# Left taps of a convolution moved to ScalarE and GpSimd for 18 more steps of a feed-forward stage

## The chip, the cores and the metric

The kernel runs on all 8 cores of one Trainium2 chip, each with its own part of the input. The metric is the device time in microseconds of the slowest core. Every core has a tensor engine (TensorE, PE in the profile), a vector engine (VectorE, DVE), a scalar engine (ScalarE, ACT), a third elementwise engine (GpSimd, POOL) and a queue that only issues transfers (SyncE, SP). They run side by side and in their own program order, and wait for one another by semaphores.

## What is computed

One layer: a gated recurrent block with a layer norm, then a feed-forward block with ternary weights, activations quantized to 8 bits, and a convolution of three taps along the tokens between its two matrix products. The change touches the convolution.

```python
def _L0_ffn_ref(x, w1, conv_w, conv_b, w2):
    h = bit_linear(x, w1)                                     # 1024 -> 4096 channels
    h = depthwise_conv1d(h.transpose(0, 2, 1), conv_w, conv_b)  # 3 taps per channel
    h = h.transpose(0, 2, 1)
    h = jax.nn.silu(h)
    return bit_linear(h, w2)                                  # 4096 -> 1024 channels

x = _layernorm(x + _L0_attn_ref(x, ...), axis=-1)
x = _layernorm(x + _L0_ffn_ref(x, L0_ffn_w1, L0_ffn_conv_w, L0_ffn_conv_b, L0_ffn_w2), axis=-1)
```

## The kernel before

Every core computes 2048 tokens. Stage B (the recurrent block) lasts until about 646 us of the span; the change leaves it alone. Stage C is the feed-forward block. It works on `NG` = 8 groups of `GW` = 256 tokens. A group has `NP` = 16 steps, and a step handles two blocks of 128 hidden channels. Steps are counted through: step n is step p = n mod 16 of group L = n div 16. The queue of each engine is written out by one loop over steps (`pe_stage_c`, `dve_stage_c`, `act_stage_c`, `pool_stage_c`), and what one iteration emits is the order in which the engine executes it.

What happens to step n:
- TensorE, `pe_m1` (L818): 16 matmuls into `ps_m1`, of which there are two, so step n waits for the eviction of step n-2.
- VectorE, `dve_evict` (L1163): scales both blocks out of `ps_m1` into `hpre`, of which there are two. The eviction of step n waits for the right taps of step n-2, and for ScalarE's reads of that buffer.
- ScalarE, `act_tap` (L1483): centre tap and bias, two activations into `sc_a` (two buffers). For some steps (`act_left(n)`) two more activations (L1493) write the left tap alone into `t_left` (two buffers).
- The left tap is added in one of two ways. Without `act_left`, VectorE does it in `dve_conv` with two fused multiply-adds (L1142). With `act_left`, GpSimd does it in `pool_left` with one add `sc_a` + `t_left` (L1660), and VectorE waits for it.
- VectorE, the second half of `dve_conv` (L1150): the right tap, two fused multiply-adds. In VectorE's order they stand one iteration later, behind the eviction of step n+1.
- ScalarE, `act_silu` (L1504): Silu into the ring `hact`, one iteration later too, behind the taps of step n+1.

Beside that, VectorE takes the maximum of four steps at a time (`dve_max`, L1204, iterations 5, 9, 13, 17, ...; in the last of a group also L1209), from step 20 on it makes the quantization factors and quantizes the group before (`dve_mx`, `dve_quant`), and ScalarE casts the result for the second product (`act_cast`). The second product (`pe_m2`, L799) begins in iteration 27 (`M2_STEP`); until then TensorE has only the first.

In iterations 0 to 32 the last three tiles (14, 15, 16) of the recurrent block's layer norm are finished between these instructions, in pieces that begin at iterations 0, 9 and 18. On VectorE: statistics (L1024, L1027) in iteration 1 of a tile, L1035 in 2, L1042 in 3, a reduction (L1049) in 7, a reciprocal (L1054) in 8. On ScalarE: square (L1381) in 5, absolute value (L1387) in 6, L1394 and a store issued behind it in 8, L1404 in 9, rounding (L1412) in 10, `qT` (L1420) with a store in 14. On GpSimd: the add of `beta` to `xtm` (L1588) in 0, and small instructions on one column in 2, 4, 6, 7 and 8. In `pool_stage_c` the left add of a step stands ahead of the pieces of the same iteration.

Of the kernel before, what the change touches and what calls it, by code (L numbers as in the profile page):

```python
# [44 lines left out]
NP = 16  # L45
# [15 lines left out]

def act_left(n):

    return n >= NP and n % NP not in (0, 2, 3, 4)


def acts_before(n):

    return sum(act_left(k) for k in range(n))
# [95 lines left out]
def build_nc():  # L165
# [966 lines left out]
    def dve_conv(v, n):  # L1132
        p = n % NP
        if act_left(n):
            v.wait_ge(left_g, acts_before(n) + 1)
        else:
            v.wait_ge(conv_a, 2 * n + 2)
            for i in range(2):
                m = 2 * p + i
                h = hpre[n % 2][:, i * HW:(i + 1) * HW]  # L1140
                sa = sc_a[n % 2][:, i * GW:(i + 1) * GW]
                v.scalar_tensor_tensor(sa, h[:, 0:GW], s_cw[:, m:m + 1], sa, OP.mult, OP.add  # L1142
                                       ).then_inc(conv_c, 1)
        for i in range(2):
            m = 2 * p + i
            h = hpre[n % 2][:, i * HW:(i + 1) * HW]
            sa = sc_a[n % 2][:, i * GW:(i + 1) * GW]
            if not act_left(n):
                v.wait_ge(conv_c, 2 * (n - acts_before(n)) + i + 1)
            v.scalar_tensor_tensor(sa, h[:, 2:2 + GW], s_cw[:, 64 + m:65 + m], sa, OP.mult,  # L1150
                                   OP.add).then_inc(conv_d, 1)
# [709 lines left out]
```

## Time and profile before

| | us |
|---|---|
| median of 3 runs (lowest, highest) | 1182.44 (1180.70, 1183.32) |
| the profiled execution | 1181.81 |
| its span on core 3, the slowest | 1179.7 |
| spans of all cores | 1172.9 to 1179.7 |
| busy on core 3: TensorE | 1096.8 (93%) |
| VectorE | 753.8 (64%) |
| ScalarE | 783.6 (66%) |
| GpSimd | 328.9 (28%) |

The busy shares are means over stages with different limits. The chain of work that ended last lies 76% on TensorE, 6% on VectorE and 5% on ScalarE. A line of the timeline tells when an instruction started, how long it took and, in brackets, how long its engine had been idle and what ended that. On one engine an instruction can start a little before its predecessor ends.

### The profile page before, as it was taken

To read this page: it belongs to the slowest core of one execution; us is meant where nothing else is said; L and a number is where in the kernel's file an instruction comes from. 1 tells how busy PE (TensorE), PEld (TensorE's weight loads), DVE (VectorE), ACT (ScalarE), POOL (GpSimd) and SP (SyncE) were. 2 spreads that over 40 slices of the span, in tenths; PEclk is the share of its full clock that TensorE was granted. 3 is DMA by queue.
4 is the path that set the end of the run, shared out by engine and by line. 5 is a ranking of instruction groups with operands and counts; after the bars stand their busy time and mean duration, and the time that the engine had idled before them with its cause. 6 is when DMAs were issued, how large, how long until landed. Compare 5 with 4: busy or idle time off the path is not lost.

```text
span 1179.7 us, 25825 instructions; the slowest of 8 cores (1172.9 to 1179.7 us)
## 1 busy us (share of the span) xinstructions
PE 1096.8 (93%) x8638; PEld 848.0 (72%) x8638; DVE 753.8 (64%) x1240; ACT 783.6 (66%) x1289; POOL 328.9 (28%) x459
## 2 busy tenths in 40 slices
PE   5987999999999999999999776799999999999987
PEld 4446888989889888888888654566666666666643
DVE  4327744252544747567572899798888888888851
ACT  4237628677682766757563666979797979797932
POOL 0024012121121535445351112324242424242411
PEclk9999999999999999999999988899999999999999
DMA  8668767878671787867658521011212121211011
GB/s 236 201 212 256 219 187 239 255 218 289 199 250 40 210 252 207 253 183 257 188 173 259 158 55 37 30 35 37 63 37 64 37 73 35 73 38 38 37 54 72
DMA packets 85442, 169.72 MB, mean 144 GB/s; under 512 B 31812, under 2 KB 48871, under 8 KB 85312
## 3 DMA queue, kind: packets, MB, share of 16 engines
q1 hardware_dynamic: 77664, 146.60, 41.4%
q10 hardware_dynamic: 7648, 21.47, 5.2%
q8 instruction: 71, 1.16, 0.4%
q14 instruction: 59, 0.48, 0.2%
HBM read 138.41 MB, written 29.64 MB: 142 GB/s over the span
## 4 chain that ended last, share of the span: by engine, by line
PE 76%; DVE 6%; issue 6%; ACT 5%; DMA 3%; SPq 1%; POOL 1%; DVEq 0%; ACTq 0%; POOLq 0%
PE ps_o L799 17%; PE ps_m L818 14%; PE ps_a L736 11%; PE ps_a L738 11%; PE ps_a L737 11%; PE ps_a L705 2%; PE ps_a L706 2%; PE ps_a L707 2%; DMA stream<-w1t_f 1%; PE ps_tr L612 1%; DVE sc_a L1150 1%; PE ps_tr L590 1%; DVE sc_a L1142 1%; PE ps_tr L680 1%; DMA w1q_hbm<-tb 1%
## 5 line engine op out<-in xcount | busy, mean ns | idle before, releaser
L818 PE MATMUL ps_m<-r1qg,w1q 128*128 128x258 bf16 x2048 | 255.2, 279 | 27.2 <-DVE hpre L1163 27.0
L818 PEld LDWEIGHTS ps_m<-r1qg,w1q 128*128 128x128 fp8e4 x2048 | 202.8, 100 | 80.5 <-issue 31.8
L799 PE MATMUL ps_o<-w2q,hq_b 128*128 128x512 fp8e4 x1024 | 241.4, 382 | 5.9 <-DVE o_t L1221 4.6
L1483 ACT ACTIVATE sc_a<-hpre,s_convb,s_cw 128x256 f32<-128x256 f32 x256 | 139.7, 593 | 69.6 <-DVE hpre L1163 63.5
L799 PEld LDWEIGHTS ps_o<-w2q,hq_b 128*128 128x128 bf16 x1024 | 100.4, 98 | 108.3 <-issue 11.7
L1660 POOL TENSOR_TENSOR sc_a<-sc_a,t_left 128x512 f32<-128x512 f32 x84 | 107.0, 1274 | 228.5 <-ACT t_left L1493 228.5
L1150 DVE SCALAR_TENSOR_TENSOR sc_a<-hpre,s_cw,sc_a 128x256 f32<-128x256 f32 x256 | 114.2, 487 | 30.0 <-POOL sc_a L1660 28.8
L736 PE MATMUL ps_a<-X_hi,Wout_hi 128*128 128x256 bf16 (+1 forms) x448 | 122.0, 272 | 3.3 <-DVE X_lo L1114 3.3
L737 PE MATMUL ps_a<-X_lo,Win_hi 128*128 128x256 bf16 (+1 forms) x448 | 122.0, 272 | 0.0
L737 PE MATMUL ps_a<-X_lo,Wout_hi 128*128 128x256 bf16 (+1 forms) x448 | 122.0, 272 | 0.0
L736 PE MATMUL ps_a<-pB_h,WD_hi 128*128 128x256 bf16 (+1 forms) x448 | 122.0, 272 | 0.0
L737 PE MATMUL ps_a<-pB_l,WD_hi 128*128 128x256 bf16 (+1 forms) x448 | 122.0, 272 | 0.0
L736 PE MATMUL ps_a<-X_hi,Win_hi 128*128 128x256 bf16 (+1 forms) x448 | 121.9, 272 | 0.0
L738 PE MATMUL ps_a<-X_hi,Win_lo 128*128 128x256 bf16 (+1 forms) x448 | 121.7, 272 | 0.0
L738 PE MATMUL ps_a<-X_hi,Wout_lo 128*128 128x256 bf16 (+1 forms) x448 | 121.6, 272 | 0.0
L738 PE MATMUL ps_a<-pB_h,WD_lo 128*128 128x256 bf16 (+1 forms) x448 | 121.6, 271 | 0.0
L1163 DVE SCALAR_TENSOR_TENSOR hpre<-ps_m,dqs 128x516 f32<-128x516 f32 x128 | 88.4, 691 | 32.0 <-PE ps_m L818 28.0
L1504 ACT ACTIVATE hact<-sc_a 128x512 f32<-128x512 f32 x128 | 84.9, 663 | 23.7 <-DVE sc_a L1150 23.6
L1643 POOL CAST tb<-tk 128x1024 fp8e4<-128x1024 int16 x64 | 75.1, 1174 | 91.0 <-DVE tk L1064 59.8
L1121 DVE SCALAR_TENSOR_TENSOR zS<-ps_a,s_boutc,zS 128x256 f32<-128x256 f32 (+1 forms) x64 | 30.3, 483 | 97.9 <-PE ps_a L738 88.7
L1459 ACT ACTIVATE pB_h<-zS 128x256 bf16<-128x256 f32 (+1 forms) x64 | 26.7, 417 | 87.6 <-DVE zS L1103 86.4
L1191 DVE TENSOR_TENSOR hq_i<-hact,ps_s 128x1024 int16<-128x1024 f32 x64 | 77.6, 1214 | 3.1 <-PE ps_s L853 1.9
(183 smaller groups left out, 2147.2 us busy)
## 6 DMA issues: line engine op xcount, KB each, us to landing
stream<-w1t_f SPq DMA_DIRECT2D x64, 512.0 KB, 6.6
stream<-w2t_f SPq DMA_DIRECT2D x64, 512.0 KB, 4.9
stream<-xo_fm SPq DMA_DIRECT2D x16, 520.0 KB, 6.2
stream<-xq_fm SPq DMA_DIRECT2D x16, 520.0 KB, 5.4
xtm<-x_tm ACTq DMA_DIRECT2D x16, 512.0 KB
r_hbm<-ab ACTq DMA_DIRECT2D x16, 512.0 KB
o_t<-r_hbm SPq DMA_DIRECT2D x16, 512.0 KB, 3.3
out_tm<-o_t SPq DMA_DIRECT2D x15, 512.0 KB, 2.7
```

Source lines behind the costliest of these rows:

```text
L736: pe.matmul(od, W_hi[ph][:, wc:wc + 128], mh, start=(k == 0), stop=False)
L737: pe.matmul(od, W_hi[ph][:, wc:wc + 128], ml, start=False, stop=False)
L738: mm = pe.matmul(od, W_lo[ph][:, wc:wc + 128], mh, start=False, stop=(k == 7 and ph != 1))
L799: mm = pe.matmul(ps_o[:, nh * 512:(nh + 1) * 512], hq_b[g % 2][:, c * GW + si * 128:c * GW + si * 128 + 128], w2q[:, c * H + nh * 512:c * ...
L818: mm = pe.matmul(ps_m1[n % 2][:, i * 512:i * 512 + HW], w1q[:, c * DH + m * 128:c * DH + m * 128 + 128], r1qg[L % 2][:, c * RQW + 1:c * RQ ...
L1150: v.scalar_tensor_tensor(sa, h[:, 2:2 + GW], s_cw[:, 64 + m:65 + m], sa, OP.mult, OP.add).then_inc(conv_d, 1)
L1163: v.scalar_tensor_tensor(hpre[n % 2][:].rearrange("p (c t) -> p c t", c=2), ps_m1[n % 2][:].rearrange("p (c t) -> p c t", c=2)[:, :, 0:HW] ...
L1191: v.tensor_tensor(hq_i[J % 2][:].rearrange("p (n i t) -> p n i t", n=2, i=2), hact[:, c0:c0 + 1024].rearrange("p (n t i) -> p n i t", n=2, ...
L1483: a.activation(sc_a[n % 2][:, i * GW:(i + 1) * GW], hpre[n % 2][:, i * HW + 1:i * HW + 1 + GW], AF.Identity, bias=s_convb[:, m:m + 1], sca ...
L1504: a.activation(hact[:, c0:c0 + 2 * GW].rearrange("p (t i) -> p i t", i=2), sc_a[n % 2][:].rearrange("p (i t) -> p i t", i=2), AF.Silu).the ...
L1643: gp.tensor_copy(tb[k % 4][:], tk[k % 2][:], saturate=False).then_inc(t2_cast, 1)
L1660: gp.tensor_tensor(sc_a[n % 2][:], sc_a[n % 2][:], t_left[k % 2][:], op=OP.add).then_inc(left_g, 1)
```

## The change

`act_left(n)` decides which steps take the path through ScalarE and GpSimd. It now holds for steps 2 to 16 and 18 to 20 too (step 17 had it already), which are 18 more. For each of them VectorE's two L1142 instructions go, ScalarE gets two L1493 activations and GpSimd one L1660 add. `acts_before(n)`, which counts the steps of that kind for the semaphores and picks the buffer of `t_left`, follows by itself. Steps 0 and 1 and steps 21 and later stay as they are.

```diff
 def act_left(n):
 
-    return n >= NP and n % NP not in (0, 2, 3, 4)
+    return n >= 2 and (n < NP + 5 or n % NP not in (0, 2, 3, 4))
```

## Rows read from the trace of the kernel before

**Rows 1.** Lines grouped by form, 647 to 749 us: names, count; busy, mean ns; idle, releasers
```profile
L818 PE MATMUL ps_m<-r1qg,w1q 128*128 128x258 bf16 x448 | 59.9, 294 | 21.9 <-DVE hpre L1163 21.7
...
L1483 ACT ACTIVATE sc_a<-hpre,s_convb,s_cw 128x256 f32<-128x256 f32 x52 | 28.4, 593 | 24.4 <-DVE hpre L1163 23.2 <-ACT ab L1394 0.6 <-ACT qT L1420 0.6
...
L1142 DVE SCALAR_TENSOR_TENSOR sc_a<-hpre,s_cw,sc_a 128x256 f32<-128x256 f32 x40 | 19.2, 522 | 1.4 <-ACT sc_a L1483 1.4
...
L1204 DVE TENSOR_REDUCE rmax<-hact 128x256 f32<-128x2048 f32 x6 | 13.7, 2276 | 0.0
...
L1024 DVE BATCH_NORM_STATS2 bst<-ps_tr 128x6 f32<-128x512 f32 x4 | 2.6, 684 | 0.0
...
L1404 ACT ACTIVATE t_s<-ab,s_rnd,lc 128x1024 f32<-128x1024 f32 x2 | 2.4, 1220 | 0.0
L1049 DVE TENSOR_REDUCE lc<-ab 128x1 f32<-128x1024 f32 x2 | 2.4, 1217 | 0.0
...
L1381 ACT ACTIVATE ab<-t_s,lc 128x1024 f32<-128x1024 f32 x2 | 2.2, 1125 | 0.0
...
L1420 ACT ACTIVATE qT<-ps_tr 128x1024 bf16<-128x1024 f32 x2 | 2.0, 997 | 0.0
```

**Rows 2.** Timeline of VectorE, steps 3 to 5: start us, duration us, instruction, idle before
```profile
659.49 0.69 DVE L1163 SCALAR_TENSOR_TENSOR hpre<-ps_m,dqs 128x516 f32<-128x516 f32 x1
...
661.67 1.28 DVE L1042 SCALAR_TENSOR_TENSOR t_s<-t_s,lc,xtm 128x1024 f32<-128x1024 f32 x1
...
662.88 0.69 DVE L1163 SCALAR_TENSOR_TENSOR hpre<-ps_m,dqs 128x516 f32<-128x516 f32 x1
663.49 0.87 DVE L1142 SCALAR_TENSOR_TENSOR sc_a<-hpre,s_cw,sc_a 128x256 f32<-128x256 f32 x2
664.27 0.88 DVE L1150 SCALAR_TENSOR_TENSOR sc_a<-hpre,s_cw,sc_a 128x256 f32<-128x256 f32 x2
665.26 0.70 DVE L1163 SCALAR_TENSOR_TENSOR hpre<-ps_m,dqs 128x516 f32<-128x516 f32 x1
```

**Rows 3.** Timeline of TensorE, from the restart on, two first-layer groups of 16 matmuls
```profile
749.30 3.60 PE L818 MATMUL ps_m<-r1qg,w1q 128*128 128x258 bf16 x16 [5.34 <-DVE hpre L1163]
...
759.19 1.94 PE L818 MATMUL ps_m<-r1qg,w1q 128*128 128x258 bf16 x16
```

**Rows 4.** Timeline of VectorE, eviction of step 22 and its right taps
```profile
731.61 0.68 DVE L1163 SCALAR_TENSOR_TENSOR hpre<-ps_m,dqs 128x516 f32<-128x516 f32 x1
...
735.84 0.88 DVE L1150 SCALAR_TENSOR_TENSOR sc_a<-hpre,s_cw,sc_a 128x256 f32<-128x256 f32 x2 [1.03 <-POOL sc_a L1660]
```

**Rows 5.** Timeline of ScalarE, taps of steps 2 and 22, Silu of step 21, taps of step 23
```profile
656.95 1.09 ACT L1483 ACTIVATE sc_a<-hpre,s_convb,s_cw 128x256 f32<-128x256 f32 x2 [0.36 <-DVE hpre L1163]
...
732.43 1.09 ACT L1483 ACTIVATE sc_a<-hpre,s_convb,s_cw 128x256 f32<-128x256 f32 x2 [3.12 <-DVE hpre L1163]
...
734.23 0.65 ACT L1504 ACTIVATE hact<-sc_a 128x512 f32<-128x512 f32 x1
734.98 1.09 ACT L1483 ACTIVATE sc_a<-hpre,s_convb,s_cw 128x256 f32<-128x256 f32 x2
```

**Rows 6.** Timeline of GpSimd, the second xtm add, step 22's left add
```profile
677.98 2.36 POOL L1588 TENSOR_TENSOR xtm<-xtm,s_betb 128x1024 f32<-128x1024 f32 x1
...
734.47 1.27 POOL L1660 TENSOR_TENSOR sc_a<-sc_a,t_left 128x512 f32<-128x512 f32 x1 [4.30 <-ACT t_left L1493]
```

**Rows 7.** Timeline of VectorE, the two pairs of taps that were held
```profile
678.34 2.68 DVE L1142 SCALAR_TENSOR_TENSOR sc_a<-hpre,s_cw,sc_a 128x256 f32<-128x256 f32 x2
...
714.50 2.80 DVE L1150 SCALAR_TENSOR_TENSOR sc_a<-hpre,s_cw,sc_a 128x256 f32<-128x256 f32 x2
```

**Rows 8.** Timeline of VectorE in the attention, two instructions
```profile
405.38 1.28 DVE L1042 SCALAR_TENSOR_TENSOR t_s<-t_s,lc,xtm 128x1024 f32<-128x1024 f32 x1
...
406.58 1.25 DVE L1114 TENSOR_TENSOR X_lo<-yf,X_hi 128x256 bf16<-128x256 f32 x1
```

**Rows 9.** Timeline of GpSimd at the same place
```profile
405.66 1.90 POOL L1643 CAST tb<-tk 128x1024 fp8e4<-128x1024 int16 x1 [1.43 <-DVE tk L1064]
```


## The prediction

> **What bounds the kernel now.** The page comes first: core 3 ends last with a span of 1179.7 us, and the profiled execution took 1181.81 us, so 2.1 us lie around the span. The change touches steps 2 to 16 and 18 to 20 of the feed-forward stage. The grouped lines of 647 to 749 us show who is late there: TensorE's first matmul of a step waits 21.7 us for the eviction `hpre` (L1163), and ScalarE's taps wait 23.2 us for the same instruction [rows 1]. In the timeline an ordinary step of VectorE has no gap: eviction at 662.88, left taps (L1142) at 663.49, right taps (L1150) at 664.27, next eviction at 665.26 [rows 2]. From this follow 0.61 us for an eviction, 0.79 for a pair of taps, and 0.98 for a pair with an eviction right behind it, which waits until the pair has written: 2.38 us a step. TensorE needs 1.8 us for a step's 16 matmuls. So VectorE is the bound, until TensorE takes over at 749.30 with the matmuls of step 28: from there on a step is the first layer's and the second layer's matmuls together, and it no longer waits for an eviction at each [rows 3]. What the changed steps gain or lose arrives at 749.30 and is carried to the end as it is.
>
> **What it removes.** 18 steps lose their two L1142 taps on VectorE: 18 x 0.79 = 14.2 us of the busy engine, 36 instructions of 0.48 us (the mean of 0.522 in [rows 1] holds one stalled instance). That would be the whole gain if VectorE stayed the bound.
>
> **What it adds.** Two more activations a step on ScalarE and an add on GpSimd between ScalarE and VectorE. All durations of that path are in the trace, since step 22 already runs so. ScalarE starts its taps 0.82 to 0.85 us after the eviction (731.61 to 732.43 [rows 4, 5]), the four activations take 1.80 us until the Silu at 734.23, and the next taps follow at 734.98, 0.75 later, as they wait for that Silu [rows 5]. GpSimd's add starts at 734.47, 2.04 us after the taps began, and VectorE's right taps at 735.84, 3.41 after them [rows 4, 6]. I write E(n), T(n), D(n) for the starts of eviction, taps and right taps of step n. VectorE's order is E(n), D(n-1), extras, E(n+1); ScalarE's is T(n), Silu(n-1), extras. Then for a step on the new path: T(n) is the later of E(n)+0.84 and the end of ScalarE's list; D(n) the later of T(n)+3.41 and E(n+1)+0.61; E(n+2) is D(n)+0.98, or D(n)+0.79 plus the extras. With two buffers this is a ring: 0.84+3.41+0.98 = 5.23 us for two steps, 2.62 a step, against 2.38 now; ScalarE alone needs 1.80+0.75 = 2.55. An ordinary step gets slower by 0.24, and now waits for VectorE's extras and for ScalarE's, which were hidden before.
>
> The extras are the last three tiles of the attention's epilogue and the maxima. From the means, each less the 0.08 to 0.1 us by which the next instruction starts early: on VectorE a maximum 2.20, statistics with aggregation 1.63, L1035 and L1042 1.2 each (661.67 to 662.88 [rows 2]), the reduction 1.13; on ScalarE square 1.12 (with its accumulator read), absolute value and rounding 1.03 to 1.04, L1394 and L1404 1.13 each, qT 0.9; L1394 and qT cost 0.6 more each, as a DMA is issued behind each before the taps ([rows 1], the last two waits of L1483).
>
> **The walk.** I went through the steps with these rules; each start is the latest of the named ones. Steps 0 and 1, E(3) = 659.49 and T(2) = 656.95 stay [rows 2, 5]. D(2) = 656.95+3.41 = 660.36. L1042 of tile 14 now has to wait for two small GpSimd instructions that stand behind the add, which gives E(4) = 662.59, E(5) = 664.87, ahead of the 665.26 of [rows 2]. Then: D(4) 666.84, maximum, E(6) 669.83, T(6) 670.67, D(5) 670.44, E(7) 671.42; ScalarE's square and absolute value hold T(7) to 674.07, so D(6) = T(6)+3.41 = 674.08, reduction, E(8) 676.00, T(8) 676.84, D(7) = T(7)+3.41 = 677.48, E(9) 678.47. L1394 with its DMA holds T(9) to 680.97; D(8) 680.25, maximum, E(10) 683.24, T(10) 684.47 (L1404), D(9) = T(9)+3.41 = 684.38.
>
> **The shared port.** Here GpSimd's 2.36 us add `xtm` (L1588) starts. Now it starts at 677.98 without idle time before it, and an L1142 issued at 678.34 ends only 0.28 us behind it (pair 2.68 instead of 0.88 us) [rows 6, 7]. The pair at 714.50 is held in the same way. An operation of VectorE with two SBUF inputs and GpSimd's adds exclude each other, and the later one waits. This holds both ways and by turns: at 405.38 VectorE's L1042 has the port, GpSimd's cast of 405.66 waits for it (1.90 us), and VectorE's next one at 406.58, issued before L1042 ended, waits for that cast (1.25 us, where such a one alone takes about 0.4) [rows 8, 9]. The Trainium skill says so too: "SBUF — State Buffer", section "Who interferes with whom", has the pair as an exclusive lock for whole instructions that goes by issue order, and two SBUF inputs on VectorE as enough to need it. By that rule, which speaks against this change, the sum is the one below; without it the first rival's sum would hold. The trace agrees with it, at 678.34 and at 405.66. On the new path VectorE's right taps are released by the left add of their own step, so they always arrive as the `xtm` add behind it starts. At step 9 the left add starts at T(9)+2.04 = 683.01 and ends 1.27 later, so `xtm` add from 684.24 to 686.60; first D(9) instruction until 686.88; left add of step 10, ready at 686.51, takes the next turn until 688.0; the second D(9) instruction follows, and VectorE goes on at 688.2. Before, this place cost one wait of 1.8 us; now 2.0+1.0.
>
> On from there: E(11) = 688.2+1.63 = 689.83, T(11) 690.67, D(10) 690.44, L1035, E(12) 692.43; ScalarE's dqs copy gives T(12) 693.31, D(11) 694.08, L1042 at 694.97 (GpSimd's small ones again), E(13) 696.18. L1042 blocks the left add of step 12 for 0.75, D(12) 697.47, maximum, E(14) 700.46, D(13) 701.07, E(15) 702.05; Silu, square and qT with its DMA hold T(15) to 706.35, absolute value T(16) to 709.75; D(15) 709.76, reduction, E(17) 711.68, T(17) 712.52, D(16) = T(16)+3.41 = 713.16, last maximum with its combination and reciprocal 3.07, E(18) 717.02, D(17) 717.63, E(19) 718.61 (the old stall at 714.50 is gone here). T(18) 717.86, T(19) 721.36; `xtm` add 721.13 to 723.49, D(18) = 721.27 and blocked by turns as before until 725.1. E(20) 726.79, E(21) 730.66 with the row maxima 1.27 and L1035, T(21) 731.50, maximum 732.06, L1042 at 734.26 and blocked 0.36 by the left add of step 21, E(22) = 735.83, T(22) = 736.67.
>
> Now T(22) is 732.43 [rows 5]: a loss of 4.2 us. Steps 22 to 28 keep their instructions, and their chain is ScalarE's from T(22) to T(24), then D(24), a maximum, E(26) and TensorE at 749.30, so the 4.2 us pass through. TensorE's own new idle time costs nothing until then: at the clock of 1.2 GHz, at which its 16 matmuls take 3.60 us [rows 3], they still fit into the 4.8 us and more between every second eviction of my walk. The execution shown gives 1181.81+4.2 = 1186.0; the median of the runs shown is 1182.44, 0.6 above it, so I predict 1186.6.
>
> **Bounds of the unknown.** Who gets the port when three instructions want it is shown by one row only. If VectorE's second tap goes ahead of the waiting left add, each of the two places costs 1.0 less: +2.2. If the taps never lost to the `xtm` add, the same walk ends at +0.3. TensorE restarts at 749.30 at the lower clock (3.60 us against 1.94 at 759.19 [rows 3]); another phase of the clock is worth up to 1.7 less on this core.
>
> **The rivals.** First, not slower: the right taps slip ahead of the `xtm` adds, as they come within 0.15 us of each other. The pair takes the port at 684.38, VectorE goes on 2 to 3 us sooner at steps 9 and 18, and the walk ends 0.3 us late: 1182.7. It decides whether VectorE is issued before GpSimd's add; against it stands that the add of 677.98 followed its predecessor without a gap, while the release of VectorE takes 0.10 after the add of 734.47 [rows 4, 6]. Second: the turns are kinder, one instruction of GpSimd only per place, +2.2: 1184.6. Third, faster: the ring does not close, because the extras of VectorE are long enough to hide ScalarE's and GpSimd's 3.41 us, and the freed 14.2 us come out nearly whole: 1182.4-14.2 = 1168.2. For it speaks that VectorE has no gap now; against it that 3.41+0.84 exceeds what VectorE has left to do in a step (1.4 us and the extras, which stand in half of the steps), and that at step 22 and behind, where the path is already in use, VectorE does wait for the add (1.03 us at 735.84 [rows 4]). Fourth, worse: left adds also meet right taps of the step before; three such at 1.27 us each: 1190.4.
>
> **How the numbers follow.** Forecast (1186.6) 0.42, kinder turns (1184.6) 0.20, taps ahead (1182.7) 0.18, faster 0.10, worse 0.10. The range takes in the taps-ahead case with some clock, and the worse case in part: 1181.8 to 1190.0. A difference of 0.2% (2.4 us) is about what a measurement of this kernel can tell from none. Slower by more: 0.42+0.10 and half of the kinder turns, 0.62. Within: 0.18 and the other half, 0.28. Faster: 0.10.
>
> **What would show it.** In the changed kernel's timeline: 18 more L1660 adds and no L1142 from step 2 to step 20; ScalarE without its waits for `hpre` (23.2 us now) and VectorE with new waits for L1660; a spacing of evictions near 2.6 us where no extras stand; L1150 instances of 2 us or more at steps 9 and 18, two at each by my reading, one by the kinder turns, none if the taps slip ahead; E(22) 4.2 us later than now, both counted from E(0); and TensorE's restart 4.2 us later, with the steps behind it unchanged. A restart before 747 would prove the ring wrong; an unchanged one would point to the port.

## The result and the profile after

The changed kernel takes 1186.68 us (median), the kernel before 1182.44: 4.24 us more. The ratio is 1.0036, with a 95% interval from 1.0021 to 1.0051. One of its seven executions took 1275.75 us with four cores at a granted clock of 0.89 to 0.91; the median of the other six is 1186.3, or 3.8 us more than before. In the text below E(n) is, as in the prediction, the start of the eviction of step n, D(n) that of its right taps and T(n) that of ScalarE's taps.

The profiled execution took 1188.17 us, with a span of 1186.6 on core 6, where before it was 1179.7 on core 3. Those 6.9 us are not all the change's. VectorE's evictions of steps 0, 11, 14, 15, 16, 22 and 26 on core 6, and the two pairs of right taps that the prediction names:

```profile
651.89 0.69 DVE L1163 SCALAR_TENSOR_TENSOR hpre<-ps_m,dqs 128x516 f32<-128x516 f32 x1 [2.78 <-PE ps_m L818]
...
686.57 3.91 DVE L1150 SCALAR_TENSOR_TENSOR sc_a<-hpre,s_cw,sc_a 128x256 f32<-128x256 f32 x2 [0.45 <-POOL sc_a L1660]
690.40 1.28 DVE L1024 BATCH_NORM_STATS2 bst<-ps_tr 128x6 f32<-128x512 f32 x2
...
692.10 0.69 DVE L1163 SCALAR_TENSOR_TENSOR hpre<-ps_m,dqs 128x516 f32<-128x516 f32 x1
...
702.88 0.69 DVE L1163 SCALAR_TENSOR_TENSOR hpre<-ps_m,dqs 128x516 f32<-128x516 f32 x1
...
704.54 0.70 DVE L1163 SCALAR_TENSOR_TENSOR hpre<-ps_m,dqs 128x516 f32<-128x516 f32 x1 [0.18 <-DVE sc_a L1150]
...
708.19 0.69 DVE L1163 SCALAR_TENSOR_TENSOR hpre<-ps_m,dqs 128x516 f32<-128x516 f32 x1 [0.18 <-DVE sc_a L1150]
...
723.75 3.88 DVE L1150 SCALAR_TENSOR_TENSOR sc_a<-hpre,s_cw,sc_a 128x256 f32<-128x256 f32 x2 [1.89 <-POOL sc_a L1660]
727.56 1.28 DVE L1024 BATCH_NORM_STATS2 bst<-ps_tr 4x6 f32<-4x512 f32 x2
...
738.26 0.68 DVE L1163 SCALAR_TENSOR_TENSOR hpre<-ps_m,dqs 128x516 f32<-128x516 f32 x1
...
755.12 0.67 DVE L1163 SCALAR_TENSOR_TENSOR hpre<-ps_m,dqs 128x516 f32<-128x516 f32 x1
```

E(0) and E(26) of the kernel before:

```profile
649.70 0.70 DVE L1163 SCALAR_TENSOR_TENSOR hpre<-ps_m,dqs 128x516 f32<-128x516 f32 x1 [2.77 <-PE ps_m L818]
...
748.48 0.67 DVE L1163 SCALAR_TENSOR_TENSOR hpre<-ps_m,dqs 128x516 f32<-128x516 f32 x1
```

E(0) is at 651.89, 2.2 us later than before, and all ahead of it is unchanged code. E(22) is at 738.26, or 86.37 us after E(0); before it was 731.61 [rows 4], 81.91 after. So the changed steps cost 4.46 us. The pairs of D(9) and D(18) took 3.91 and 3.88 us, where an ordinary pair takes 0.88; in the kernel before the held pairs took 2.68 and 2.80 [rows 7]. GpSimd beside them (one line per instruction; L1588 is the `xtm` add, L1660 the left add):

```profile
685.20 1.27 POOL L1660 TENSOR_TENSOR sc_a<-sc_a,t_left 128x512 f32<-128x512 f32 x1 [2.71 <-ACT t_left L1493]
686.43 2.35 POOL L1588 TENSOR_TENSOR xtm<-xtm,s_betb 128x1024 f32<-128x1024 f32 x1
688.94 1.26 POOL L1660 TENSOR_TENSOR sc_a<-sc_a,t_left 128x512 f32<-128x512 f32 x1 [0.16 <-issue]
...
722.38 1.27 POOL L1660 TENSOR_TENSOR sc_a<-sc_a,t_left 128x512 f32<-128x512 f32 x1 [2.55 <-ACT t_left L1493]
723.61 2.34 POOL L1588 TENSOR_TENSOR xtm<-xtm,s_betb 4x1024 f32<-4x1024 f32 x1
725.92 1.44 POOL L1660 TENSOR_TENSOR sc_a<-sc_a,t_left 128x512 f32<-128x512 f32 x1
...
733.72 1.29 POOL L1597 TENSOR_TENSOR lc<-lc,s_mhalf 4x1 f32<-4x1 f32 x1
```

The `xtm` add starts 0.04 us before the left add ahead of it ends (686.43 against 686.47), and VectorE's D(9) comes at 686.57, too late. The add ends at 688.78. The left add of step 10 begins at 688.94 and ends at 690.20, and VectorE's next instruction starts at 690.40, only then. At step 18 it is the same with 722.38, 723.61 and 725.92. ScalarE's taps of step 22 in the changed kernel:

```profile
739.08 1.09 ACT L1483 ACTIVATE sc_a<-hpre,s_convb,s_cw 128x256 f32<-128x256 f32 x2 [2.68 <-DVE hpre L1163]
...
740.88 0.65 ACT L1504 ACTIVATE hact<-sc_a 128x512 f32<-128x512 f32 x1
```

T(22) is 87.19 us after E(0), and was 82.73 after it [rows 5]: again 4.46, with the Silu 1.80 behind as before. TensorE at the restart:

```profile
749.57 1.03 PE L799 MATMUL ps_o<-w2q,hq_b 128*128 128x512 fp8e4 x4
755.94 3.60 PE L818 MATMUL ps_m<-r1qg,w1q 128*128 128x258 bf16 x16 [5.35 <-DVE hpre L1163]
```

TensorE waits 5.35 us for the eviction of step 26 and restarts at 755.94, again with 3.60 us for its 16 matmuls [rows 3]. Counted from E(0) that is 104.05 us against 99.60 before, 4.45 more, and from there to the end of the span it is 430.7 against 430.4. What the changed steps lose goes through.

The grouped lines of 649 to 756 us, which end just behind the restart:

```profile
L818 PE MATMUL ps_m<-r1qg,w1q 128*128 128x258 bf16 x449 | 64.8, 309 | 27.1 <-DVE hpre L1163 27.1
...
L1660 POOL TENSOR_TENSOR sc_a<-sc_a,t_left 128x512 f32<-128x512 f32 x24 | 31.8, 1324 | 70.2 <-ACT t_left L1493 70.1 <-issue 0.2
L1483 ACT ACTIVATE sc_a<-hpre,s_convb,s_cw 128x256 f32<-128x256 f32 x53 | 28.9, 592 | 20.5 <-DVE hpre L1163 18.6 <-ACT qT L1420 1.1 <-ACT ab L1394 0.6
L1150 DVE SCALAR_TENSOR_TENSOR sc_a<-hpre,s_cw,sc_a 128x256 f32<-128x256 f32 x51 | 28.4, 597 | 19.9 <-POOL sc_a L1660 19.9
L1493 ACT ACTIVATE t_left<-hpre,s_cw 128x256 f32<-128x256 f32 x48 | 21.4, 493 | 0.0
L1163 DVE SCALAR_TENSOR_TENSOR hpre<-ps_m,dqs 128x516 f32<-128x516 f32 x27 | 18.6, 689 | 5.9 <-PE ps_m L818 4.7 <-DVE sc_a L1150 0.7 <-ACT t_left L1493 0.2
...
L1042 DVE SCALAR_TENSOR_TENSOR t_s<-t_s,lc,xtm 128x1024 f32<-128x1024 f32 x2 | 2.6, 1283 | 0.3
```

L1660 stands 24 times in this stretch and L1493 48 times, which are the 18 new steps and the six old ones. VectorE's right taps now wait 19.9 us for GpSimd's left add, before 4.4. TensorE's 27.1 us hold the 5.35 of the restart, which [rows 1] stop short of: without them it is 21.7 us, as before. ScalarE's wait for `hpre` fell from 23.2 to 17.9 over the same 52 taps; the 53rd stands behind E(26) and waited 0.7. VectorE waits for TensorE only at E(0) and E(1), 4.7 us in all against 4.6 before, so TensorE and its clock delayed no eviction of the changed steps.

### The profile page after: what moved, and what is told of

Its sections match the earlier page's. It is cut to its first block, busy times and chain, and to the rows that moved or that the text cites. A ratio compares the mean times of both kernels' runs of the same rounds, so it can differ in the third digit from the quotient of the medians.

```text
span 1186.6 us, 25876 instructions; the slowest of 8 cores (1177.3 to 1186.6 us)
## 1 busy us (share of the span) xinstructions
PE 1104.4 (93%) x8638; PEld 853.2 (72%) x8638; DVE 744.0 (63%) x1204; ACT 796.3 (67%) x1325; POOL 353.0 (30%) x477
## 4 chain that ended last, share of the span: by engine, by line
PE 76%; ACT 6%; issue 6%; DVE 5%; DMA 3%; POOL 2%; SPq 1%; ACTq 0%; DVEq 0%; POOLq 0%
PE ps_o L799 17%; PE ps_m L818 14%; PE ps_a L736 11%; PE ps_a L737 11%; PE ps_a L738 11%; PE ps_a L705 2%; PE ps_a L706 2%; PE ps_a L707 2%; DMA stream<-w1t_f 1%; ACT t_left L1493 1%; PE ps_tr L612 1%; POOL sc_a L1660 1%; PE ps_tr L590 1%; ACT sc_a L1483 1%; PE ps_tr L680 1%
## 5 line engine op out<-in xcount | busy, mean ns | idle before, releaser
L818 PE MATMUL ps_m<-r1qg,w1q 128*128 128x258 bf16 x2048 | 259.7, 283 | 27.1 <-DVE hpre L1163 27.1
L818 PEld LDWEIGHTS ps_m<-r1qg,w1q 128*128 128x128 fp8e4 x2048 | 205.3, 101 | 81.7 <-issue 30.8
L1660 POOL TENSOR_TENSOR sc_a<-sc_a,t_left 128x512 f32<-128x512 f32 x102 | 131.1, 1285 | 279.5 <-ACT t_left L1493 279.4
L1150 DVE SCALAR_TENSOR_TENSOR sc_a<-hpre,s_cw,sc_a 128x256 f32<-128x256 f32 x256 | 118.4, 504 | 48.5 <-POOL sc_a L1660 47.8
L1493 ACT ACTIVATE t_left<-hpre,s_cw 128x256 f32<-128x256 f32 x204 | 91.0, 493 | 0.0
```

What stands on the lines that cost most here:

```text
L818: mm = pe.matmul(ps_m1[n % 2][:, i * 512:i * 512 + HW], w1q[:, c * DH + m * 128:c * DH + m * 128 + 128], r1qg[L % 2][:, c * RQW + 1:c * RQ ...
L1493: a.activation(t_left[k % 2][:, i * GW:(i + 1) * GW], hpre[n % 2][:, i * HW:i * HW + GW], AF.Copy, scale=s_cw[:, m:m + 1]).then_inc(left_a, 1)
L1660: gp.tensor_tensor(sc_a[n % 2][:], sc_a[n % 2][:], t_left[k % 2][:], op=OP.add).then_inc(left_g, 1)
```

## The experiments

All of them are compared by one number of the profile, from E(0) to E(26), which releases TensorE's restart: 98.78 us in the kernel before, 103.23 in the changed one. Over the eight cores of one execution it lies within 0.04 us in either of these two kernels, so it is much sharper than the time of a whole execution; in number 6 six cores spread over 0.14. The theory (ring and port) is the prediction's: a ring of VectorE, ScalarE and GpSimd that is a little too long, and the exclusion of VectorE's two-input taps and GpSimd's adds. A step has a cover where a maximum or a tile's instruction of VectorE stands behind its eviction and hides some of the 3.41 us of the new path.

**1. The taps first, then the xtm add.** In the changed kernel, two `xtm` adds wait for VectorE:

```diff
             gp.wait_ge(xtm_ld, 16 * (t + 1))
+            if slot > NSLOT:
+                gp.wait_ge(conv_d, 2 * (slot - NSLOT + 1))
             gp.tensor_tensor(xtm[0:e, :], xtm[0:e, :], s_betb[0:e, :], op=OP.add
```

> The changed kernel, except that GpSimd's xtm adds of tiles 15 and 16 wait until VectorE's right taps of the same step are written. Ring and port: the taps of steps 9 and 18 take 0.88 us again instead of 3.9, and the walk of the prediction, made again with this wait and set off against the changed kernel as measured (eviction 0 to eviction 26 in 103.23 us, 98.78 before), gives 3.6 us less: 99.6 us, so about 0.8 us slower than before, 1183.2. ScalarE's load alone as the cause: no change against the changed kernel, 1186.7. TensorE's lower clock as the cause: the same, 1186.7.

E(0) to E(26): 99.54 us, 3.69 less than the changed kernel; 1180.92 us against 1180.86 of the kernel before beside it, ratio 0.9998 (0.9987 to 1.0010). VectorE and GpSimd around step 9 in this kernel:

```profile
682.52 0.88 DVE L1150 SCALAR_TENSOR_TENSOR sc_a<-hpre,s_cw,sc_a 128x256 f32<-128x256 f32 x2 [0.46 <-POOL sc_a L1662]
683.31 1.29 DVE L1024 BATCH_NORM_STATS2 bst<-ps_tr 128x6 f32<-128x512 f32 x2
...
687.24 0.88 DVE L1150 SCALAR_TENSOR_TENSOR sc_a<-hpre,s_cw,sc_a 128x256 f32<-128x256 f32 x2 [1.52 <-POOL sc_a L1662]
```

```profile
681.13 1.28 POOL L1662 TENSOR_TENSOR sc_a<-sc_a,t_left 128x512 f32<-128x512 f32 x1 [2.71 <-ACT t_left L1493]
683.54 2.37 POOL L1590 TENSOR_TENSOR xtm<-xtm,s_betb 128x1024 f32<-128x1024 f32 x1 [1.13 <-DVE sc_a L1150]
685.86 1.27 POOL L1662 TENSOR_TENSOR sc_a<-sc_a,t_left 128x512 f32<-128x512 f32 x1
```

The pair D(9) is back at 0.88 us. The `xtm` add runs at 683.54, under the statistics at 683.31, which read PSUM and are not held (1.29 us). D(10) now waits 1.52 us for the left add that queues behind it, a smaller price. ScalarE has all the work of the changed kernel here, so that work isn't the cause of those 3.69 us; and TensorE's clock isn't, as no eviction behind E(1) waits for TensorE in the changed kernel. What is left over the kernel before is 0.76 us, but that kernel is held by the port too, as number 2 shows. In the kernels with this wait all lines behind it have numbers higher by two.

**2. The same wait in the kernel before**, the same diff on `before`.

> The kernel before with the same one wait and nothing else. Ring and port: both held pairs of taps (2.68 and 2.80 us) become 0.88, which the walk puts at 3.5 us less: eviction 0 to 26 in 95.3 us, 1179.0 in all. If the port only matters on the new path: within 0.5 us of the kernel before.

95.49 us, 3.29 less than before; ratio 0.9970 (0.9956 to 0.9983), 1178.38 us. The old kernel lost to the port as well:

```profile
677.22 0.70 DVE L1163 SCALAR_TENSOR_TENSOR hpre<-ps_m,dqs 128x516 f32<-128x516 f32 x1
677.84 0.87 DVE L1142 SCALAR_TENSOR_TENSOR sc_a<-hpre,s_cw,sc_a 128x256 f32<-128x256 f32 x2
678.62 0.88 DVE L1150 SCALAR_TENSOR_TENSOR sc_a<-hpre,s_cw,sc_a 128x256 f32<-128x256 f32 x2
```

The pair at 677.84 answers to the 2.68 us of 678.34 [rows 7]. Two pairs were still held a little, 1.01 us at 686.04 and 1.24 at 717.84, by the `xtm` adds at their new places (684.02 to 686.37 and 716.05 to 718.39). With the wait in both kernels the change costs 99.54 - 95.49 = 4.05 us: the wait gives back nearly the same in either, and doesn't take the change's loss away.

**3. Steps 2 to 15 alone, and 4. steps 16 and 18 to 20 alone.**

```diff
-    return n >= 2 and (n < NP + 5 or n % NP not in (0, 2, 3, 4))
+    return n >= 2 and (n < NP or n % NP not in (0, 2, 3, 4))          # 3
+    return n >= NP and (n < NP + 5 or n % NP not in (0, 2, 3, 4))     # 4
```

> The first part of the change alone, steps 2 to 15. Ring and port: one double turn at step 9 and the ring of 2.62 us, by the walk 2.5 us later at eviction 26, with the small GpSimd instructions ahead of L1042 up to 3.1: 101.3 to 101.9 us, about 1185.2. ScalarE's load as the cause: 14 of 18 steps, so 14/18 of the loss, 3.5 us, with no stall at step 9 needed.

> The other part alone, steps 16 and 18 to 20. Ring and port: the double turn at step 18 in place of the old stall; the walk gives 1.6 us later at eviction 26: 100.4 us, about 1184.0. ScalarE's load as the cause: 4 of 18 steps, 1.0 us.

Number 3: 102.41 us, a loss of 3.63, more than the 3.1 that I had allowed and close to the 3.5 of a loss by ScalarE's load; ratio 1.0037 (1.0025 to 1.0049). Taken alone it would speak for that rival, which number 5 refutes. Number 4: 100.49 us, a loss of 1.71; ratio 1.0012 (0.9997 to 1.0027), by itself not told from nothing. Held pairs of VectorE in 3 and in 4:

```profile
683.35 3.91 DVE L1150 SCALAR_TENSOR_TENSOR sc_a<-hpre,s_cw,sc_a 128x256 f32<-128x256 f32 x2 [0.45 <-POOL sc_a L1660]
...
717.09 2.80 DVE L1150 SCALAR_TENSOR_TENSOR sc_a<-hpre,s_cw,sc_a 128x256 f32<-128x256 f32 x2
```

```profile
676.48 2.68 DVE L1142 SCALAR_TENSOR_TENSOR sc_a<-hpre,s_cw,sc_a 128x256 f32<-128x256 f32 x2
...
716.95 3.88 DVE L1150 SCALAR_TENSOR_TENSOR sc_a<-hpre,s_cw,sc_a 128x256 f32<-128x256 f32 x2 [1.90 <-POOL sc_a L1660]
```

Each part brings its own double turn (3.91 and 3.88) and keeps the other's old single one (2.80 and 2.68). The parts sum to 5.34 us, 0.9 more than the whole. Those 0.9 lie between E(17) and E(18): this stretch takes 5.25 us before, 5.40 in the changed kernel, 5.60 in number 3 and 5.92 in number 4, where D(16) waits 1.37 us for its left add and in the changed kernel 0.76. Why the two parts meet there as they do stays open. In number 4 four steps of 18 bring 1.7 us, where a loss in proportion would be 1.0.

**5. Six steps with nothing behind them**, 4, 6, 8, 14, 15 and 18, in the kernel before:

```diff
-    return n >= NP and n % NP not in (0, 2, 3, 4)
+    return n in (4, 6, 8, 14, 15, 18) or n >= NP and n % NP not in (0, 2, 3, 4)
```

> The kernel before with six more steps on the path through ScalarE and GpSimd, chosen where VectorE has little or nothing else to do behind them: 4, 6, 8, 14, 15, 18. It frees 6 x 0.79 = 4.7 us of VectorE. Ring and port: the walk gives 4.3 us later at eviction 26, 103.1 us after eviction 0 where before has 98.8: as bad as the whole change with a third of its steps, about 1185. A rival by which the loss follows the number of steps moved: a third of 4.45, 1.5 us.

103.37 us, a loss of 4.59 with a third of the steps; ratio 1.0035 (1.0021 to 1.0048). Two pairs were held, each by one `xtm` add alone:

```profile
679.09 3.03 DVE L1150 SCALAR_TENSOR_TENSOR sc_a<-hpre,s_cw,sc_a 128x256 f32<-128x256 f32 x2 [1.11 <-POOL sc_a L1660]
...
719.99 2.87 DVE L1150 SCALAR_TENSOR_TENSOR sc_a<-hpre,s_cw,sc_a 128x256 f32<-128x256 f32 x2 [1.90 <-POOL sc_a L1660]
```

They waited for the left add (1.11 and 1.90 us idle) and then took 3.03 and 2.87. Together that is only 0.42 more than the two held pairs of the kernel before, so most of the 4.59 is the ring's. By ScalarE's load it would have been 1.5.

**6. Seven steps with a cover behind them**, and **7. the same with the wait of number 1**:

```diff
-    return n >= NP and n % NP not in (0, 2, 3, 4)
+    return n in (2, 3, 5, 9, 11, 13, 20) or n >= NP and n % NP not in (0, 2, 3, 4)
```

> The kernel before with seven more steps on that path, chosen where a maximum or a tile's instruction of VectorE stands behind them and hides the 3.41 us: 2, 3, 5, 9, 11, 13, 20. Ring and port: the walk gives 2.7 to 3.0 us earlier at eviction 26, 95.9 us, about 1178. Loss by the number of steps: 1.7 us later.

> The same seven steps, and GpSimd's xtm adds of tiles 15 and 16 wait until VectorE's right taps of their step are written. Ring and port: both gains, by the walk 6.8 us earlier at eviction 26, 92.0 us, with none of the taps held; 1174 to 1175 in all, 0.994 of the kernel before. If the two gains overlap: between 3.5 and 6.

Number 6: 97.47 us, a gain of 1.31, not the 2.7 to 3.0 expected; ratio 0.9986 (0.9971 to 1.0002), so the time alone doesn't show a gain. Number 7: 93.49, a gain of 5.29 where 6.8 was expected; 1175.52 us, ratio 0.9954 (0.9935 to 0.9973). Of number 7's 5.29 the wait alone gives 3.29 (number 2), so its seven steps bring 2.00. The direction is the theory's and refutes a loss by the number of steps, but both are 1.5 us short. Half of that is in their rows. VectorE and GpSimd of number 6, row maxima of step 20:

```profile
725.20 0.92 DVE L1179 TENSOR_SCALAR acol<-acol 128x2 f32<-128x2 f32 x1
```

```profile
724.84 1.26 POOL L1660 TENSOR_TENSOR sc_a<-sc_a,t_left 128x512 f32<-128x512 f32 x1 [7.63 <-ACT t_left L1493]
```

L1179, a `tensor_scalar` on 128x2 elements with one SBUF input, takes 0.92 us instead of 0.17: it ends when the left add does. In number 7 it is 0.84. I had put step 20 on the path for 0.79 us, and this took most of it back. Another wait of number 7 is new, but cost nothing; E(15), E(16) and the left taps of step 15:

```profile
698.75 0.69 DVE L1163 SCALAR_TENSOR_TENSOR hpre<-ps_m,dqs 128x516 f32<-128x516 f32 x1 [0.18 <-DVE sc_a L1150]
...
701.84 0.70 DVE L1163 SCALAR_TENSOR_TENSOR hpre<-ps_m,dqs 128x516 f32<-128x516 f32 x1 [0.82 <-PE ps_m L818]
703.39 0.88 DVE L1142 SCALAR_TENSOR_TENSOR sc_a<-hpre,s_cw,sc_a 128x256 f32<-128x256 f32 x2 [0.85 <-ACT sc_a L1483]
```

E(16) waits 0.82 us for TensorE, which was late for none of the evictions from step 2 to 26 in the kernel before. But the taps behind it wait for ScalarE anyway (0.85), and from E(15) to E(17) it is 7.37 us here and 7.39 in numbers 6 and 11, where E(16) doesn't wait for TensorE. So 0.7 to 0.8 us of the missing 1.5 are explained, and the rest stays open.

**8. Without the left taps.** In the kernel before, steps 2 to 16 and 18 to 20 compute no left tap at all, on any engine:

```diff
-            for i in range(2):
+            for i in range(0 if 2 <= n < NP + 5 else 2):
                 m = 2 * p + i
...
-            if not act_left(n):
-                v.wait_ge(conv_c, 2 * (n - acts_before(n)) + i + 1)
+            if not act_left(n) and not 2 <= n < NP + 5:
+                v.wait_ge(conv_c, 2 * (n - acts_before(n) - (18 if n >= NP + 5 else 0)) + i + 1)
```

> The kernel before, with the left taps of steps 2 to 20 other than 17 left out altogether: neither VectorE nor ScalarE and GpSimd compute them. It shows what the freed 14.2 us of VectorE are worth with no path put in their place. Ring and port: nearly all, the walk gives 11.5 us earlier at eviction 26 (87.3 us), about 1169.5, so the new path costs the difference to the changed kernel, 16 us. If another engine were the bound close behind VectorE: less than 5 us.

87.39 us, 11.39 less than before; 1168.83 us, ratio 0.9897 (0.9879 to 0.9915). Of VectorE's 14.2 us 11.39 come out, so they were for the most part on the path, and no other engine stood close behind. The new path and its waits cost 15.84 us, 87.39 to 103.23, of which the wait of number 1 gives back 3.69.

**9. The xtm add on one column**, and **10. the small instructions first**, one execution of each, both on the changed kernel:

```diff
+            hc = H if slot <= NSLOT else 1
-            gp.tensor_tensor(xtm[0:e, :], xtm[0:e, :], s_betb[0:e, :], op=OP.add
+            gp.tensor_tensor(xtm[0:e, 0:hc], xtm[0:e, 0:hc], s_betb[0:e, 0:hc], op=OP.add
```

```diff
+            stats = i < LADDER_STEPS and tile_piece(NSLOT + i, 2) is not None
+            if stats:
+                pool_tile(gp, NSLOT + i)
             if i < NP * NG and act_left(i):
                 pool_left(gp, i)
...
-            if i < LADDER_STEPS:
+            if i < LADDER_STEPS and not stats:
                 pool_tile(gp, NSLOT + i)
```

> The changed kernel, with the xtm adds of tiles 15 and 16 done for one column only; the rest of that addition of beta is left out. It takes the 2.36 us of GpSimd and of the port away and leaves all waits. Ring and port: from 103.2 us between eviction 0 and 26 the walk takes 5.3, so 97.9 us, 3.6 of them the held taps (as with the wait, 99.5 us) and the rest left adds that no longer queue behind xtm. If the order of the queue were all: the same as with the wait, 99.5.

> The changed kernel, with GpSimd's two small instructions per tile that L1042 waits for put ahead of the left add of their iteration instead of behind it. The prediction gave them 0.2 to 0.3 us at each of the three tiles, and by the walk with the measured differences the evictions 4, 13 and 22 lose up to 0.3 each: eviction 0 to 26 in 102.4 to 102.9 us instead of 103.2. If L1042 had its slack: 103.2.

Number 9: 97.69 us, 1.85 less than with the wait, so the left adds that queue behind `xtm` (D(10) waits 1.52 us in number 1) have their price beside the held taps. Number 10: 102.80 us, 0.43 less than the changed kernel, in the expected range.

**11. A version from all of this**: steps 2, 3, 5, 9, 11 and 13 on the new path, the wait of number 1 and the order of number 10.

> The kernel before with steps 2, 3, 5, 9, 11, 13 on the new path (step 20 stays on VectorE, as its left add held a 128x2 tensor_scalar of VectorE for 0.67 us), the wait ahead of the xtm adds, and the small GpSimd instructions ahead of the left add. 0.4 to 0.8 us better than the version with seven steps: eviction 0 to 26 in 92.7 to 93.1 us; 1175.3, 0.995 of the kernel before.

92.93 us, 5.85 less than before; 1175.04 us, ratio 0.9938 (0.9922 to 0.9954). It beats both kernels. Against number 7 it is 0.56 us better by the profile, which the two times can't tell apart, and against the wait alone (number 2) 2.56.

## Why the prediction was right, and where not

**The sum.** Predicted +4.2 us and 1186.6 us; measured +4.46 at E(22) and 1186.68. That the time agrees to a tenth is luck: the six executions other than the longest spread over 4 us, and their median is 1186.3. The 4.46 isn't. The walk against the profile, both from E(0):

| | predicted | measured | before |
|---|---|---|---|
| E(5) | 15.17 | 15.25 | 15.56 |
| E(9) | 28.77 | 28.81 | 28.03 |
| E(11) | 40.13 | 40.21 | 38.05 |
| E(15) | 52.35 | 52.65 | 51.75 |
| E(17) | 61.98 | 62.21 | 58.95 |
| E(20) | 77.09 | 77.36 | 71.66 |
| E(22) | 86.13 | 86.37 | 81.91 |

**The shared port.** Right: both places and both turns, 3.91 and 3.88 us where the walk has 3.9. But the port is not the whole loss, nor 3.69 us of it, as number 1 alone would suggest: the kernel before pays for the port as well. Without the long adds the changed kernel is 5.54 us shorter (number 9), and the kernel before at least 3.29 (number 2, with two pairs still held by 0.13 and 0.36). So about 2 us of the 4.45 are the long adds' (the held pairs grew by 2.31), and the other 2.2 to 2.7, an estimate from numbers 2 and 9, are the ring, less the freed time of VectorE. No run leaves the adds out of the kernel before. The walk without the port's losses, +0.3, stands against 0.76 in number 1. The rival of kinder turns falls with the two long pairs (it asked for 2.9), and so does the one in which the taps go ahead. The worse one asked for three more pairs held by left adds, and every other pair of right taps from step 2 to step 22 takes 0.86 to 0.88 us. The rule named from the Trainium skill ("SBUF — State Buffer", "Who interferes with whom"), an exclusive lock for whole instructions by issue order, agrees with the order at 686.43 and 686.57.

**The ring.** Right: E(14), E(15) and E(16) stand 1.66 and 3.65 us apart, 5.31 for two steps where 5.23 was worked out, and number 5 shows that six steps without a cover lose as much as the whole change, while number 7 gains with the covered ones. "Spacing near 2.6" was true only of the mean of two: one eviction of a pair came right behind the other. The faster rival, that VectorE's extras would hide the 3.41 us, asked for too much; of the 14.2 us that it promised 11.39 come out where no path is put in their place (number 8).

**What failed.** The step "ScalarE without its waits for `hpre` (23.2 us now)" was wrong: they are 17.9. It didn't follow from the walk either, whose rule T(n) = E(n)+0.84 has ScalarE waiting for evictions that were themselves delayed. It changed no term of the sum. Two terms were too small. One is GpSimd's power (L1597, one column) ahead of L1042 of tile 15:

```profile
696.58 0.69 POOL L1597 TENSOR_TENSOR lc<-lc,s_mhalf 128x1 f32<-128x1 f32 x1
...
697.37 1.28 DVE L1042 SCALAR_TENSOR_TENSOR t_s<-t_s,lc,xtm 128x1024 f32<-128x1024 f32 x1
```

It took 0.69 us where it took 0.57 before, and L1042 starts 1.01 us after D(11) instead of the walk's 0.89. Number 10 gains 0.23 us at tile 14, 0.22 at tile 15 and nothing at tile 16, where the walk had 0.23, 0.10 and nothing. The other is the distance from a pair to the eviction right behind it: 1.05 to 1.06 us at E(5), E(7), E(15), E(16) and E(19) instead of 0.98. The fall-through was right: the restart is 4.45 us later and again at 3.60 us for the first 16 matmuls.

**What the expectations missed.** Number 3 lost 0.5 us more than the upper end. Numbers 6 and 7 gained 1.5 less than the walk; the held `tensor_scalar` (0.75 and 0.67) is seen, and the rest stays open. The walk left it out, as it doesn't occur in the kernel before.

## What to carry to other kernels

Here, moving work off the engine that bounds the stage paid only where the detour was no longer than what that engine had to do meanwhile: put the longer path on the steps that have a cover (here a 2.2 us maximum or a tile's instruction), not on all. When a GpSimd operation releases VectorE, see what GpSimd does next: where it was a long add and VectorE's released operation had two SBUF inputs, VectorE lost at all nine such places (in the changed kernel and in numbers 3, 4, 5, 6 and 10), and one wait that lets VectorE go first gave 3.3 us in the old kernel, where the whole move costs 4.5. A walk through one stage, with start-to-start distances from the timeline, came within 0.3 us for the changed kernel, where the freed busy time has the wrong sign; for numbers 6 and 7 the same walk was 1.5 us off, about half of it by an instruction that was held there and in no row of the kernel before.

## What the runs showed that I had not expected

VectorE's `tensor_scalar` on 128x2 elements was held by GpSimd's left add, 0.92 us in number 6 and 0.84 in number 7 instead of 0.17, though it has one SBUF input. A reduction of VectorE (1.20 us at 747.35, in the kernel before) and statistics from PSUM (1.29 us in number 1) ran beside GpSimd's adds unhurt. GpSimd's power on a single column, 0.57 us alone, took 1.29 beside a pair of VectorE's taps. E(0) of the slowest core moved by up to 4.4 us from one profiled execution to another (647.57 to 651.92) with the same code ahead of it, as much as the effect studied.
